# Two units' value products in one run, between the two chunks of scores of every second unit, in the first attention

### Which function is being tuned?

```python
q = x @ Wq
latent_kv = (x @ Wk + x @ Wv) @ W_down_kv
k_rec, v_rec = latent_kv @ W_up_k, latent_kv @ W_up_v
scores = einsum('bhqd,bhkd->bhqk', heads(q), heads(k_rec)) * scale
scores = scores * exp(-LAMBDA_DECAY * TIME_STEP * abs(i - j))
attn = softmax(scores, axis=-1)
out = einsum('bhqk,bhkd->bhqd', attn, heads(v_rec))
return x + out @ Wo
```

### Which lines change?

It acts on kind A alone. A unit with an even number has its two chunks of scores and no products; a unit with an odd number has its first chunk, then the products of the units three and two before, then its second chunk. Steps stay behind the unit that they were behind.

```diff
                     if kind_of(n) == "A":
 
                         scores_a(n, u, 0)
-                        if steps:
+                        if u % 2:
+                            behind(g - 1)
                             behind(g)
                         scores_a(n, u, 1)
-                        if not steps:
-                            behind(g)
                     else:
                         scores_b(n, u)
                         behind(g)
```

### What does the profiler show before the change?

The page is one execution under the profiler, slowest core; times in us unless marked ns, Lnnn a source line. Parts: engine busy times, 40 slices in busy tenths (PEclk is TensorE's granted clock), DMA queues, the critical chain, the costliest instruction groups (busy, mean ns, idle before and its releaser), DMA issues.

```text
span 538.2 us, 11513 instructions
## 1 busy us (share of the span) xinstructions
PE 496.6 (92%) x4439; PEld 197.3 (37%) x4439; DVE 401.7 (75%) x1050; ACT 424.6 (79%) x488; POOL 349.1 (65%) x365
## 2 busy tenths in 40 slices
PE   9889999989999899999998998989898989899895
PEld 7622323323333233332332343434343434333344
DVE  3556887887778877688778587878787878677676
ACT  3389998989889899898897777777777777777852
POOL 5663575775656856667585396969696969666311
PEclk9899999999999999999998899999999999999999
DMA  6832131230322302313111011121212121110000
GB/s 245 264 100 70 49 122 28 93 105 11 118 70 78 115 6 99 99 56 113 29 60 25 1 60 26 60 45 61 45 60 45 60 40 64 28 58 7 21 21 23
DMA packets 59961, 36.06 MB, mean 67 GB/s; under 512 B 30816, under 2 KB 57088, under 8 KB 59776
## 3 DMA queue, kind: packets, MB, share of 16 engines
q1 hardware_dynamic: 58512, 34.24, 21.3%
q10 hardware_dynamic: 1392, 1.05, 0.6%
HBM read 8.27 MB, written 5.51 MB: 26 GB/s over the span
## 4 chain that ended last, share of the span: by engine, by line
PE 56%; DVE 25%; ACT 11%; issue 4%; POOL 3%; DMA 1%; DVEq 0%; ACTq 0%
PE o_bank L993 22%; ACT probs L793 11%; PE scores L933 5%; PE scores L936 4%; PE aux_bank L883 4%; DVE mix_k L1234 3%; DVE scores L1108 3%; PE aux_bank L903 3%; PE aux_bank L898 3%; PE aux_bank L900 3%; PE aux_bank L906 3%; PE scores L949 2%; DVE o_blocks L1191 2%; PE aux_bank L887 2%; DVE gated L1243 2%
## 5 line engine op out<-in xcount | busy, mean ns | idle before, releaser
L793 ACT ACTIVATE probs<-scores 128x1024 f32<-128x1024 f32 (+1 forms) x448 | 405.4, 965 | 89.5 <-DVE scores L1108 82.9
L1108 DVE TENSOR_TENSOR scores<-scores,pack_fold 128x256 f32<-128x256 f32 x256 | 106.1, 425 | 57.5 <-PE scores L936 55.5
L993 PE MATMUL o_bank<-probs,v_heads 128*32 128x512 f32 x1024 | 138.1, 611 | 4.3 <-DVE o_blocks L1191 4.3
L993 PE MATMUL o_bank<-probs,v_shared 128*32 128x512 f32 (+3 forms) x1024 | 88.6, 441 | 0.0
L936 PE MATMUL scores<-stack 32*128 32x256 f16 (+3 forms) x512 | 66.2, 300 | 2.6 <-DMA stack<-parts 2.2
L668 POOL TENSOR_TENSOR residual<-gated,residual 128x512 f32<-128x512 f32 x15 | 19.1, 1272 | 56.0 <-DVE gated L1243 56.0
L933 PEld LDWEIGHTS scores<-stack 32*128 32x128 f16 x384 | 16.4, 91 | 105.1 <-ACT probs L793 92.5
L1108 DVE TENSOR_TENSOR scores<-scores,pack_rest 128x256 f32<-128x256 f32 x128 | 50.3, 420 | 5.5 <-PE scores L949 4.1
L949 PE MATMUL scores<-stack 32*128 32x256 f16 (+3 forms) x512 | 44.2, 302 | 9.6 <-ACT probs L793 9.4
L933 PE MATMUL scores<-stack 32*128 32x256 f16 (+2 forms) x384 | 47.8, 279 | 2.9 <-ACT probs L793 2.5
L535 POOL TENSOR_SCALAR pre_normed<-residual,pre_moments,pre_rstd 128x128 f32<-128x128 f32 x60 | 48.8, 825 | 2.6 <-POOL pre_rstd L649 2.5
(11 more groups left out here) (156 smaller groups left out, 729.6 us busy)
## 6 DMA issues: line engine op xcount, KB each, us to landing
stack<-parts SPq DMA_DIRECT2D x154, 128.0 KB, 2.1
turned_dram<-blocks_turned SPq DMA_DIRECT2D x13, 256.0 KB, 2.2
pre_xt<-turned_dram SPq DMA_DIRECT2D x52, 64.0 KB, 2.6
out_dram<-residual SPq DMA_DIRECT2D x7, 256.0 KB, 2.3
pack_rest<-pack_rest_dram SPq DMA_DIRECT2D x1, 1742.0 KB, 9.8
stack<-parts ACTq DMA_DIRECT2D x6, 128.0 KB, 3.2
pack_fold<-pack_fold_dram SPq DMA_DIRECT2D x1, 576.0 KB, 5.9
stack<-stack SPq DMA_DIRECT2D x8, 64.0 KB, 1.9
```

The lines of the kernel that those rows point to most:

```text
L793: act.activation(dst, src, ACT.Exp, scale=scale / (LIFT * LIFT)).then_inc(exp_done, 1)
L993: last = pe.matmul(o_bank[32 * j:32 * j + 32, q0:S], v, probs[:, g % 4, j, col:col + S - q0], start=first, stop=final and kt == 3)
L1108: dve.tensor_tensor(blocks, blocks, table_ap(table, 2), op).then_inc(diag_done, 1)
```

### How long did it take before?

| what | value |
|---|---|
| median of 3 runs | 539.91 us (537.26 to 562.99) |
| the profiled execution, its own time | 539.96 us |
| the profiled execution, its span in the profile | 538.2 us |
| PE (TensorE matmul) busy | 496.6 us, 92% |
| ACT (ScalarE) busy | 424.6 us, 79% |
| DVE (VectorE) busy | 401.7 us, 75% |
| POOL (GpSimd) busy | 349.1 us, 65% |

### What happened to the run time?

Slower: a run takes 4.2% more time than it did.

| | before | changed |
|---|---|---|
| median | 538.59 us (4 runs) | 559.85 us (4 runs, 558.13 to 563.02) |
| ratio changed / before | | 1.0419, 95% interval 1.0335 to 1.0503 |
| profiled execution: its time, its span | 539.96 us, 538.2 us | 558.13 us, 556.3 us |
| a job of kind A at full clock | 34.90 us | 36.77 us |

The first row of before holds one execution more than the table ahead of the prediction; one of the four, 562.99 us, was disturbed, and the ratio leaves it out.

The account below looks back on a forecast made before the run. In kind A, TensorE was taken to set the pace, with ScalarE also close to the limit. Gains of 2.6 less costs of 2.0 give 0.6 us a job, 5 us over eight jobs, from 540 to about 535 us, range 527 to 545.

Parts of the forecast that it names:

- The gains: Per job of kind A: adjacent chunks 1.2 us, products in one run 0.8 us, no wait for o_bank 0.6 us; 2.6 us together.
- The costs: Per job of kind A: later mix_k about 0.7 us, drained slots and bunched diagonals another 1.3 us; 2.0 us together.
- ScalarE takes 0.956 us a chunk, TensorE sets the pace: Kind A: ScalarE about 31 us of a 35 us job; TensorE sets the pace except just after a job's turn.
- Adjacent chunks and products in one run save 1.2 + 0.8 us a job: TensorE: all eight even units get adjacent chunks, about four before, 1.2 us less; joined products save 0.1 us a pair, 0.8 us.
- The wait for the emptied o_bank, 0.6 us, goes: The products' wait for the emptied o_bank, 0.6 us a job, goes, as they come one unit later.
- The step that waits for mix_k gets it 0.7 us later: Feed-forward step already waiting 0.9 us for mix_k gets it about 0.7 us later; VectorE first does unit 11's delayed diagonal.
- Drained slots and bunched diagonals give back 1.3 us: Odd units' second chunk comes 2 us after the first, not 1 us; drained slots and bunched diagonals cost 1.3 us a job.
- ScalarE's slack of nearly 4 us takes most of its idling: Where its slots run down, ScalarE idles about 1 us; its slack of nearly 4 us a job takes most of that.
- The rival: ScalarE starves at all eight pairs of products, 1 us each beyond slack: job 1.5 us longer, kernel 552 us; no own chance.

### Why was the prediction wrong?

It forecast 535 us, 5 less, and gave a chance of 0.12 to slower by over 2%; the kernel took 559.85 us against 538.59, a ratio of 1.0419 (1.0335 to 1.0503). The gains were seen nearly right, 2.6 us a job forecast and 2.3 measured. The costs were not, 2.0 us a job forecast and 4.4 measured as new waits (2.7 for VectorE, 1.7 for ScalarE). That nets 2.1 us a job, near the 1.87 us by which it got longer.

The main cause of the loss: TensorE now reaches steps of the shared `aux` bank sooner after the last chunk than VectorE can hand over what they need, and more often waits for ScalarE to free a slot. In one job of kind A TensorE's waits for VectorE grew from 1.4 to 3.5 us, those for ScalarE from 0.4 to 2.1 us, and the job from 34.90 to 36.77 us. Moving five pieces of VectorE's work forward in the changed kernel took 0.98 us off the job (559.85 to 551.24 us for the kernel); the same moves in the old order made its job 0.4 us longer. Exponentials over 768 of the 1,024 columns (810 ns each and not 1,025) took 0.79 us off the changed kernel's job and 0.43 off that of the kernel before. Both together took 1.77 us off the changed kernel's job.

- "ScalarE takes 0.956 us a chunk, TensorE sets the pace": right on ScalarE. Its mean time of an exponential did not change (965 and 963 ns). TensorE's own work no longer set the pace of the changed kernel: it was busy for 31.63 of the 36.76 us of a job, before for 33.31 of 34.90.
- "Adjacent chunks and products in one run save 1.2 + 0.8 us a job": near in the sum. Busy time of TensorE in one job fell by 1.7 us. A run of 16 matmuls took 1.85 us where two of eight took 0.99 to 1.00 each, 0.13 us less a pair and 1.0 us a job, so that some 0.6 us is left for the adjacent chunks, half of what was forecast. The forecast counted the chunks of the even units alone; units 3, 11 and 13 had adjacent chunks before and have the run between them now. That this is the missing half is not shown. The Trainium skill, TensorEngine Tiling (Array Packing), Key Properties, says that a change of tiling mode drains the engine. The 0.13 us that one run fewer saves fit that, but no run here shows that they are the drain.
- "The wait for the emptied o_bank, 0.6 us, goes": right; it is nowhere in the changed kernel.
- "The step that waits for mix_k gets it 0.7 us later, as VectorE does the delayed diagonal of unit 11 first": this is the step that failed, not in the item but in the count. I asked which of the existing waits would grow, and found one. I did not walk VectorE's program past each odd unit. Three more hand-overs come late: the read-out of the norms (1.2 us of new waiting at the step post_xt, unit 10), relu_k (0.9 us at ffn_r, unit 14) and the transpose into o_t (0.3 us at wo, unit 4). All stand in VectorE's program behind work that waits for the end of the run or for the chunk behind it, and the step that needs each comes in the next even unit, which no longer has any products. mix_k itself grew only from 0.8 to 1.1 us. So VectorE's new waits were 2.7 us a job, against 0.7. The late second diagonal is not the whole reason: with the run put behind the second chunk, so that this diagonal comes early, the waits for relu_k and o_t were gone, but those for the norms and mix_k were 1.2 us each. The norms there stand behind the read-out of `o_bank`, which starts only when the run ends.
- "Drained slots and bunched diagonals give back 1.3 us; ScalarE's slack of nearly 4 us takes most of its idling": the wait for slots was 1.7 us more a job, close to the size, but the thought behind it was wrong, so the closeness is luck. Slack is an average. A slot that was filled late frees late: after the second chunk of an odd unit come two chunks and then a third that needs its slot, and TensorE waited up to 0.5 us for slots, however idle ScalarE had been before. ScalarE in fact had more idle time in the changed kernel (106.0 against 89.5 us).
- The clock was not in the sum. In two of six jobs of the profiled execution it fell from 2.4 to 1.2 GHz, 1.87 us each time; the kernel before had no fall in its jobs from 75 to 284 us.
- The rival, "a job gets 1.5 us longer, the kernel takes 552 us, because ScalarE starves at every run", came near the size (1.87 us a job) for a reason that is at most half of it: moving VectorE's work alone took off 0.98 of the 1.87 us, and with shorter exponentials in both kernels 1.51 remained.

What stays open: both remedies together leave the changed kernel's job 0.53 us above that of the kernel before with short exponentials (35.00 and 34.47 us), with 1.8 us of waiting for mix_k; that this chain is the whole rest was not tried. Nor were the first 4.5 us, up to the middle of job 1, taken apart, nor what a shorter run in the new order would cost.

### What carries over to other kernels?

Before regrouping the work of the busiest engine, write down for each shared buffer what now stands between its last use and its next claim, and which instructions the other engine has ahead of the hand-over in its own program order; an engine at 75% with in-order work can still be late every time. The 0.13 us that two runs save when they become one have to be weighed against the waits that the same matmuls were hiding when they were spread out. With a ring of three slots the fourth chunk needs diagonal and exponential of the first (1.5 us here) covered by other work of TensorE.

### What did the runs show of the hardware?

In several jobs TensorE's clock fell right behind a short wait. In the changed kernel the granted clock went from 1.00 to 0.50, 2.4 to 1.2 GHz, right behind the 1.2 us of waiting for the norms that ended at 193.05 us (columns: stretch in us and its length, then busy us and instructions of PE, PEld, DVE, ACT and POOL, granted clock, DMA share, GB/s):

```profile
192.00:194.00 2.00, 0.95 (x8) 0.53 (x8) 1.60 (x5) 2.00 (x3) 1.92 (x3) 0.94 0.55 187
194.00:196.00 2.00, 2.00 (x16) 0.58 (x16) 1.46 (x4) 1.42 (x2) 1.63 (x2) 0.50 0.61 203
```

The run of products there took 3.34 us and not 1.85. The same wait at the same place in the next job (231.69 us) had no such effect, so the wait alone does not decide it. Of six jobs each, two had a fall in the changed kernel, three with shorter exponentials, two with these and VectorE's work moved forward, five with the run behind the second chunk, and none with VectorE's work moved forward alone, where TensorE still waited 1.0 us for mix_k in each job. The kernel before has a fall as well, behind these jobs: it waited 1.6 us for mix_k up to 291.39 us, and its granted clock was 0.58 from 292 to 296 us. What decides between two equal waits was not tried.

Levels in between, such as 0.94, are means over a stretch. The Trainium skill, TensorE: Matmul & The Clock Gate, Part 1, lists two states of this gate, 1.2 and 2.4 GHz. The lengths of the changed kernel's runs fit that: 1.85 us at 1.00, and 3.34 and 3.54 us where the clock had fallen.
